# First norm and batch norm in steps of 14 node tiles, the rows shared by three engines

## The chip, the cores and the metric

One core of a Trainium2 chip. The metric is the device time of one execution in microseconds. Three executions of the kernel before gave 6759.16, 6772.4 and 6790.24 us: median 6772.4. The engines are TensorE (PE, its weight loads PEld), VectorE (DVE), ScalarE (ACT), GpSimd (POOL) and SyncE (SP); SP here only issues DMAs.

## The reference, cut to what matters

A graph network over 50,000 nodes with 64 features and 50,000 edges. Four residual blocks follow each other, each on the normalised rows of x. The change concerns the norm ahead of the first block, and what follows the attention block (batch norm over the nodes, residual sum, norm):

```
h = jnp.maximum(_layernorm(x, axis=-1), 0.0)
x = x + _L0_gnn_ref(h, deg_isqrt[:, None], L0_gnn_weight, L0_gnn_bias, src, dst)
...
    out = out.mean(axis=1) + bias
    mu = out.mean(axis=0)
    var = out.var(axis=0)
    out = gamma * (out - mu) * jax.lax.rsqrt(var + BN_EPS) + beta
    return jax.nn.relu(out)
x = x + _L2_gnn_ref(...)
h = jnp.maximum(_layernorm(x, axis=-1), 0.0)
```

`_layernorm` subtracts the mean of a row and divides by the square root of its variance plus 1e-5.

## The kernel before

The nodes are padded to 50,176, that is T = 392 tiles of 128. All of x stays in SBUF for the whole kernel (`x_sb`, 128 partitions x 392 tiles x 64 features, float32). HS = 7 tiles make a slice (56 slices, 224 KB each in DRAM), BODY = 14 tiles make a body (GI = 28 bodies). The kernel is a row of stages, each a block of one program per engine, and a stage begins when all engines and the DMAs of the one ahead are done: prepare, attention_weights, plan, **first_norm**, window_numbers, two layers, edge_rows, segment_max, attention, **batch_norm**, three typed layers. Between engines nothing but semaphores sets the order; within an engine the program order does, and a waiting instruction holds all behind it.

`first_norm` (L1792) works in slices through two slots of every small buffer. DVE's `variances` (L1857) takes the statistics of seven tiles and combines them to the variances; ACT's `root` (L1821) takes the square root; DVE's `scales` (L1869) takes the reciprocal, waits until ACT has used the slot's old scales, and writes scale and offset; ACT's `rows` (L1825) normalises seven tiles, one ACTIVATE each, waits for itself, and issues the store of the slice to `node_g` (L1836). The statistics go to rows of `ln` that ACT's `rows` doesn't read, so they are taken before that wait. Beside it POOL (L1806) and SP (L1814) copy a 4 KB window of the edge types and of the destinations for each slice, DRAM to DRAM.

`batch_norm` (L2577) also works in slices. SP loads 7 tiles of the attention's output, turned, as 64 partitions x 896 (`oT`, L2594), each as soon as its slot is free. DVE's `affine` (L2654) applies the batch norm's scale and offset to give `rT`; PE turns seven tiles into PSUM (L2615); DVE takes max(.,0) and adds `x_sb` into `xn` (L2663); POOL copies `xn` back to `x_sb` (L2604); `normalise` (L1764) takes statistics and scales, with the next `affine` in the middle; ACT's `rows_out` (L2625) does root, seven ACTIVATEs (L2632) and issues the store (L2636). So loads are issued by SP and stores by ACT, and the two don't wait for each other.

Of the kernel before, what the change touches and what calls it, by code (L numbers as in the profile page):

```python
# [4 lines left out]
P = 128  # L5
F = 64
HEADS = 4
HF = HEADS * F
HS = 7
# [16 lines left out]
def build_gnn(nc, a, out):  # L26
# [47 lines left out]
    with ctx:  # L74
# [1716 lines left out]

        def first_norm(tag):  # L1792
            with nc.cleanup_on_exit(), ExitStack() as c, nc.Block() as block:
                tb = lambda name, shape, dt=f32: c.enter_context(nc.sbuf_tensor(tag + name, shape, dt))
                two = lambda name: [nc.alloc_semaphore(f"{tag}{name}{s}") for s in range(2)]
                g = tb("g", [P, 2, HS, F]); bs = tb("bs", [P, 2, HS, 6]); ln = tb("ln", [P, 2, 8, HS])
                var_ok, sd_ok, ln_ok, g_ok, stored, go = two("var_ok"), two("sd_ok"), two("ln_ok"), two("g_ok"), two("stored"), nc.alloc_semaphore(tag + "go")

                copied, copied2 = nc.alloc_semaphore(tag + "copied"), nc.alloc_semaphore(tag + "copied2")
                window = lambda ap, at: ap[bass.ds(at, WR)].rearrange("(q p) -> q p", p=P)  # L1800

                @block.gpsimd
                def _(pool):
                    with nc.gpsimd.Fori(0, NS) as n:
                        begin = nc.gpsimd.value_load(starts[0:1, bass.ds(n, 1)], min_val=0, max_val=FRONT + NP)
                        pool.dma_start(window(type_win, n * WR), window(type_all, begin)).then_inc(copied2, 16)  # L1806
                    pool.wait_ge(copied2, 16 * NS)

                @block.sync
                def _(sp):  # L1810
                    with nc.sync.Fori(0, NS) as n:
                        begin = nc.sync.value_load(starts[0:1, bass.ds(n, 1)], min_val=0, max_val=FRONT + NP)
                        for to, of in ((dst_win, dst_all),):
                            sp.dma_start(window(to, n * WR), window(of, begin)).then_inc(copied, 16)  # L1814
                    sp.wait_ge(copied, 16 * NS)

                @block.scalar
                def _(act):
                    A = nc.scalar

                    def root(j, s):  # L1821
                        act.wait_ge(var_ok[s], j + 1)
                        A.activation(ln[:, s, 4, :], ln[:, s, 3, :], ACT.Sqrt, bias=eps[:, 0:1], scale=1.0 / F).then_inc(sd_ok[s], 1)

                    def rows(j, s, first):  # L1825
                        act.wait_ge(ln_ok[s], j + 1)
                        if not first:
                            act.wait_ge(stored[s], 16 * j)
                            A.sem_inc(go, 1)
                        for t in range(HS):  # L1830
                            ins = A.activation(g[:, s, t, :], x_sb[:, bass.ds(j * BODY + s * HS + t, 1), :].rearrange("p o f -> p (o f)"),
                                               ACT.Relu, bias=ln[:, s, 1, t:t + 1], scale=ln[:, s, 0, t:t + 1])
                        ins.then_inc(g_ok[s], 1)
                        act.wait_ge(g_ok[s], j + 1)
                        A.sem_inc(go, 1)
                        act.dma_start(tiles(node_g[bass.ds((j * BODY + s * HS) * P, HS * P), :]), g[:, s, :, :]).then_inc(stored[s], 16)  # L1836

                    def body(j, first, last):
                        root(j, 1)
                        rows(j, 0, first)  # L1840
                        if not last:
                            root(j + 1, 0)
                        rows(j, 1, first)
                    root(0, 0)
                    body(0, True, False)
                    with A.Fori(1, GI - 1) as j:
                        body(j, False, False)
                    body(GI - 1, False, True)
                    for s in range(2):
                        act.wait_ge(stored[s], 16 * GI)  # L1850

                @block.vector
                def _(dve):
                    v = nc.vector
                    L = lambda s, r: ln[:, s, r, :]

                    def variances(j, s):  # L1857
                        for t in range(HS):
                            v.bn_stats(bs[:, s, t, :], x_sb[:, bass.ds(j * BODY + s * HS + t, 1), :].rearrange("p o f -> p (o f)"))
                        v.drain()  # L1860
                        v.tensor_tensor(L(s, 7), bs[:, s, :, 1], bs[:, s, :, 4], ALU.add)
                        v.tensor_tensor(L(s, 2), bs[:, s, :, 1], bs[:, s, :, 4], ALU.subtract)
                        v.tensor_tensor(L(s, 3), bs[:, s, :, 2], bs[:, s, :, 5], ALU.add)
                        v.drain()
                        v.tensor_tensor(L(s, 2), L(s, 2), L(s, 2), ALU.mult)
                        v.drain()
                        v.scalar_tensor_tensor(L(s, 3), L(s, 2), F / 4.0, L(s, 3), ALU.mult, ALU.add).then_inc(var_ok[s], 1)

                    def scales(j, s, first):  # L1869
                        tl = bass.ds(j * BODY + s * HS, HS)  # L1870
                        dve.wait_ge(sd_ok[s], j + 1)
                        v.reciprocal(L(s, 5), L(s, 4))
                        v.drain()
                        if not first:
                            dve.wait_ge(g_ok[s], j)
                            v.sem_inc(go, 1)
                        v.tensor_tensor(L(s, 0), L(s, 5), norm[:, tl], ALU.mult)
                        v.drain()
                        v.scalar_tensor_tensor(L(s, 1), L(s, 7), -0.5, L(s, 0), ALU.mult, ALU.mult).then_inc(ln_ok[s], 1)

                    def body(j, first, last):
                        variances(j, 1)
                        scales(j, 0, first)
                        if not last:
                            variances(j + 1, 0)
                        scales(j, 1, first)
                    variances(0, 0)
                    body(0, True, False)
                    with v.Fori(1, GI - 1) as j:
                        body(j, False, False)  # L1890
                    body(GI - 1, False, True)


# [683 lines left out]
        def batch_norm(tag):  # L2577
            with nc.cleanup_on_exit(), ExitStack() as c, nc.Block() as block:
                tb = lambda name, shape, dt=f32: c.enter_context(nc.sbuf_tensor(tag + name, shape, dt))
                sm = lambda name: nc.alloc_semaphore(tag + name)  # L2580
                two = lambda name: [sm(f"{name}{s}") for s in range(2)]
                oT = tb("oT", [F, 2, HS * P]); rT = tb("rT", [F, 2, HS * P])
                xn = tb("xn", [P, 2, HS, F]); h = tb("h", [P, 2, HS, F])
                bs = tb("bs", [P, 2, HS, 6]); ln = tb("ln", [P, 2, 8, HS])
                loaded, r_ok, turned, x_ok, x_kept, var_ok, sd_ok, ln_ok, h_ok, stored, go = (
                    two("loaded"), two("r_ok"), two("turned"), two("x_ok"), two("x_kept"), two("var_ok"), two("sd_ok"), two("ln_ok"), two("h_ok"), two("stored"), sm("go"))

                @block.sync
                def _(sp):
                    def body(j, first):  # L2590
                        for s in range(2):
                            if not first:
                                sp.wait_ge(r_ok[s], j)
                            sp.dma_start(oT[:, s, :], gat_rows[:, bass.ds((j * BODY + s * HS) * P, HS * P)]).then_inc(loaded[s], 16)  # L2594
                    body(0, True)
                    with nc.sync.Fori(1, GI) as j:
                        body(j, False)

                @block.gpsimd
                def _(pool):  # L2600
                    with nc.gpsimd.Fori(0, GI) as j:
                        for s in range(2):
                            pool.wait_ge(x_ok[s], j + 1)
                            nc.gpsimd.tensor_copy(x_sb[:, bass.ds(j * BODY + s * HS, HS), :], xn[:, s, :, :]).then_inc(x_kept[s], 1)  # L2604

                @block.tensor
                def _(pe):
                    def body(j, first):
                        for s in range(2):
                            pe.wait_ge(r_ok[s], j + 1)  # L2610
                            if not first:
                                pe.wait_ge(x_ok[s], j)
                            pe.sem_inc(go, 1)
                            for t in range(HS):
# [117 lines left out]
```

## Time and profile before

| what | value |
|---|---|
| median of three executions | 6772.4 us |
| the profiled execution | 6746.68 us |
| its span in the trace | 6745.1 us |
| busy share of the span: PE, DVE, POOL, ACT | 65%, 52%, 42%, 33% |
| first_norm, from DVE's first statistics to the next stage's first DMA | 329.24 to 532.77 us |
| batch_norm, from the first load's issue to the next stage's first DMA | 4277.34 to 4518.16 us |

The profile is one execution, taken by the hardware profiler. A row of the timeline gives the start in us from the span's start, the duration in us, the engine (a "q" behind its name marks its instruction queue, which issues DMAs), the line of the kernel, the operation, output<-input, shape, how many merged instructions, and in brackets the idle time before them and what ended it.

### The profile page before, as it was taken

To read this page: it belongs to the slowest core of one execution; us is meant where nothing else is said; L and a number is where in the kernel's file an instruction comes from. 1 tells how busy PE (TensorE), PEld (TensorE's weight loads), DVE (VectorE), ACT (ScalarE), POOL (GpSimd) and SP (SyncE) were. 2 spreads that over 40 slices of the span, in tenths; PEclk is the share of its full clock that TensorE was granted. 3 is DMA by queue.
4 is the path that set the end of the run, shared out by engine and by line. 5 is a ranking of instruction groups with operands and counts; after the bars stand their busy time and mean duration, and the time that the engine had idled before them with its cause. 6 is when DMAs were issued, how large, how long until landed. Compare 5 with 4: busy or idle time off the path is not lost. (4 is left out here: it accounts for less than half of the span.)

```text
span 6745.1 us, 89039 instructions
## 1 busy us (share of the span) xinstructions
PE 4393.0 (65%) x26272; PEld 3765.7 (56%) x26272; DVE 3539.0 (52%) x9258; ACT 2200.7 (33%) x5554; POOL 2825.2 (42%) x2867
## 2 busy tenths in 40 slices
PE   6502565546666787776659999415777477757777
PEld 5402555536655454554447777315777467656677
DVE  8862555624444565665579999762323223323333
ACT  6572544513333232232225444551111111111111
POOL 0014554255543677776500000025554455545553
PEclk9855666667777787887779999656777677777777
DMA  6033666645654222222222222343444344434444
GB/s 171 6 68 82 145 144 141 134 92 126 127 116 104 63 66 66 66 68 62 50 42 55 53 52 55 81 95 80 97 93 98 69 92 96 92 81 90 96 93 91
DMA packets 1695961, 589.73 MB, mean 87 GB/s; under 512 B 1606839, under 2 KB 1626102, under 8 KB 1695498
## 3 DMA queue, kind: packets, MB, share of 16 engines
q1 hardware_dynamic: 1189958, 380.24, 25.6%
q10 hardware_dynamic: 416196, 116.81, 7.7%
q0 software_dynamic: 89600, 90.32, 6.7%
q8 instruction: 80, 1.31, 0.1%
q14 instruction: 127, 1.04, 0.0%
HBM read 378.26 MB, written 222.06 MB: 89 GB/s over the span
## 5 line engine op out<-in xcount | busy, mean ns | idle before, releaser
L1944 POOL DMA_INDIRECT early<-node_g,src_w x1176 | 1141.7, 971 | 1036.1 <-DMA edge_h<-early 583.8
L1944 POOL DMA_INDIRECT l1ring<-node_g,src_w x392 | 373.5, 953 | 444.7 <-DMA edge_h<-l1ring 243.0
L1091 POOL DMA_INDIRECT fscat<-node_g,early x392 | 439.2, 1120 | 263.5 <-issue 114.3
L1206 DVE TENSOR_TENSOR fslz<-bank,fsy 128x512 f32<-128x512 f32 x448 | 267.0, 621 | 497.6 <-issue 290.9
L1944 POOL DMA_INDIRECT l0ring<-node_g,src_w x392 | 375.4, 958 | 346.2 <-DMA edge_h<-l0ring 219.8
L2604 POOL COPY x_sb<-fbxn 128x448 f32 x56 | 31.5, 562 | 1140.0 <-DVE fbxn L2663 1140.0
L1093 POOL DMA_INDIRECT fscat<-node_g,early x392 | 433.9, 1107 | 128.2 <-issue 128.2
L1182 ACT ACTIVATE fsy<-bank 128x512 f32<-128x512 f32 x448 | 242.3, 544 | 737.1 <-remote 234.6
L2021 PE MATMUL bank<-l0S,l0msg 128*128 128x128 f32 x1568 | 297.8, 366 | 146.2 <-issue 97.6
L1141 PE MATMUL bank<-Wlr,fscatT 128*128 128x256 f32 x784 | 273.1, 433 | 171.6 <-ACT fscatT L1173 147.6
L2021 PE MATMUL bank<-l1S,l1msg 128*64 128x128 f32 x1568 | 300.6, 312 | 124.8 <-issue 124.2
L2021 PEld LDWEIGHTS bank<-l0S,l0msg 128*128 128x128 f32 x1568 | 279.8, 276 | 158.9 <-issue 153.6
L2390 PE MATMUL bank<-early,faS 128*128 128x256 f32 x1568 | 357.1, 386 | 0.0
L2390 PEld LDWEIGHTS bank<-early,faS 128*128 128x128 f32 x1568 | 296.1, 192 | 73.9 <-issue 35.2
L2021 PE MATMUL bank<-l5S,l5msg 128*128 128x128 f32 x1568 | 248.7, 323 | 123.2 <-issue 71.1
L2021 PE MATMUL bank<-l3S,l3msg 128*128 128x128 f32 x1568 | 245.0, 321 | 124.0 <-issue 79.2
L2021 PE MATMUL bank<-l4S,l4msg 128*128 128x128 f32 x1568 | 240.4, 316 | 114.5 <-issue 69.1
L2542 DVE SCALAR_TENSOR_TENSOR faagg<-bank,early,famine 128x64 f32<-128x64 f32 x1568 | 305.8, 276 | 6.2 <-ACT famine L2443 1.6
L2021 PEld LDWEIGHTS bank<-l1S,l1msg 128*64 128x64 f32 x1568 | 223.9, 161 | 150.7 <-issue 150.6
L2021 PEld LDWEIGHTS bank<-l5S,l5msg 128*128 128x128 f32 x1568 | 233.8, 236 | 130.0 <-issue 129.4
L2021 PEld LDWEIGHTS bank<-l3S,l3msg 128*128 128x128 f32 x1568 | 231.8, 234 | 128.1 <-issue 128.1
L2021 PEld LDWEIGHTS bank<-l4S,l4msg 128*128 128x128 f32 x1568 | 226.5, 229 | 120.7 <-issue 120.4
(328 smaller groups left out, 11365.2 us busy)
## 6 DMA issues: line engine op xcount, KB each, us to landing
node_g<-amax ACTq DMA_DIRECT2D x168, 224.0 KB
edge_h<-early SPq DMA_DIRECT2D x168, 224.0 KB
early<-node_g,src_w POOLq DMA_INDIRECT x1176
l0msg<-edge_a SPq DMA_DIRECT2D x56, 256.0 KB
l0msg<-edge_h SPq DMA_DIRECT2D x56, 256.0 KB
l1msg<-edge_h SPq DMA_DIRECT2D x56, 256.0 KB
alpha<-edge_h SPq DMA_DIRECT2D x56, 256.0 KB
l3win<-edge_h SPq DMA_DIRECT2D x56, 256.0 KB
```

Source lines behind the costliest of these rows:

```text
L1091: pool.indirect_dma_start(out=cat[:, s, t, 0:F], out_offset=None, in_=node_g, in_offset=bass.IndirectOffsetOnAxis(ap=src_i[:, col], axis=0 ...
L1093: pool.indirect_dma_start(out=cat[:, s, t, F:2 * F], out_offset=None, in_=node_g, in_offset=bass.IndirectOffsetOnAxis(ap=dst_i[:, col], ax ...
L1141: nc.tensor.matmul(to, catT[:, t * P:(t + 1) * P], Wlr[:, :], start=True, stop=False)
L1182: A.activation(y[:, g % 2, 0:t1 - t0, :], z_bank(g)[:, 0:(t1 - t0) * HF].rearrange("p (t c) -> p t c", c=HF), ACT.Copy, scale=SLOPE).then_ ...
L1206: v.tensor_tensor(lz[:, kind, t0:t1, :], z_bank(g)[:, 0:(t1 - t0) * HF].rearrange("p (t c) -> p t c", c=HF), y[:, g % 2, 0:t1 - t0, :], AL ...
L1944: pool.indirect_dma_start(out=ring[:, n % RING, t, :], out_offset=None, in_=table_in, in_offset=bass.IndirectOffsetOnAxis(ap=src_w[:, n * ...
L2021: ins = nc.tensor.matmul(to, msg[:, s, t + q, :], S[:, s, BAND * t + q, :], start=(q == 0 and not sage), stop=(q == BAND - 1))
L2390: ins = nc.tensor.matmul(bank[b][:, (t - t0) * HF:(t - t0 + 1) * HF], S[:, s, BAND * t + q, :], M[:, s, t + q, 0:HF], start=(q == 0), stop ...
L2542: ins = v.scalar_tensor_tensor(agg[:, s, t, h, :], bank[b][:, lo:lo + F], cc[:, 0, t, h:h + 1], mine[:, t, h, :], ALU.mult, ALU.add)
L2604: nc.gpsimd.tensor_copy(x_sb[:, bass.ds(j * BODY + s * HS, HS), :], xn[:, s, :, :]).then_inc(x_kept[s], 1)
```

## The change

In both stages everything goes in steps of 14 tiles, written out instead of looped, and the norm of the rows is divided: ACT does the first 9 (first_norm) or 8 (batch_norm) tiles of a step with one ACTIVATE each; for the other 5 or 6 POOL subtracts the mean and DVE does max(.,0) times scale. SP issues the stores. In first_norm SP also makes both window copies, two windows of each kind ahead of a store. In batch_norm ACT applies the affine with the Relu (14 tiles in one ACTIVATE), DVE adds PSUM to `x_sb` in place in two halves, and the copy back is gone.

```diff
+        def row_statistics(v, bs, ln, rows_of, mean_ok, var_ok):
+            L = lambda r: ln[:, r, :]
+            for t in range(BODY):
+                v.bn_stats(bs[:, t, :], rows_of(t))
+            v.drain()
+            v.tensor_tensor(L(0), bs[:, :, 1], bs[:, :, 4], ALU.add)
+            v.tensor_tensor(L(1), bs[:, :, 1], bs[:, :, 4], ALU.subtract)
+            v.tensor_tensor(L(2), bs[:, :, 2], bs[:, :, 5], ALU.add)
+            v.drain()
+            v.tensor_scalar(L(7), L(0), 0.5, None, ALU.mult).then_inc(mean_ok, 1)
+            v.tensor_tensor(L(1), L(1), L(1), ALU.mult)
+            v.drain()
+            v.scalar_tensor_tensor(L(3), L(1), F / 4.0, L(2), ALU.mult, ALU.add).then_inc(var_ok, 1)
...
         def first_norm(tag):
...
+                @block.gpsimd
+                    for j in range(GI):
+                        s = j % 2
+                        pool.wait_ge(mean_ok, j + 1)
+                        if j >= 2:
+                            pool.wait_ge(g_dve, j - 1)
+                        nc.gpsimd.tensor_tensor(d[:, s, :, :], x_sb[:, j * BODY + ACT_TILES:(j + 1) * BODY, :],
+                                                ln[:, s, 7, ACT_TILES:].unsqueeze(2).to_broadcast((P, REST, F)), ALU.subtract).then_inc(d_ok, 1)
+                @block.sync
...
+                    for j in range(GI):
+                        windows(2 * j)
+                        windows(2 * j + 1)
+                        sp.wait_ge(g_act, j + 1)
+                        sp.wait_ge(g_dve, j + 1)
+                        sp.dma_start(tiles(node_g[j * BODY * P:(j + 1) * BODY * P, :]), g[:, j % 2, :, :]).then_inc(stored[j % 2], 16)
+                @block.scalar
...
+                    def rows(j):
+                        s = j % 2
+                        act.wait_ge(ln_ok, j + 1)
+                        if j >= 2:
+                            act.wait_ge(stored[s], 16 * (j // 2))
+                        for t in range(ACT_TILES):
+                            ins = A.activation(g[:, s, t, :], x_sb[:, j * BODY + t, :], ACT.Relu, bias=ln[:, s, 6, t:t + 1], scale=ln[:, s, 5, t:t + 1])
+                        ins.then_inc(g_act, 1)
+                    root(0)
+                    for j in range(GI):
+                        if j + 1 < GI:
+                            root(j + 1)
+                        rows(j)
+                @block.vector
...
+                    def variances(j):
+                        if j >= 2:
+                            dve.wait_ge(g_act, j - 1)
+                        row_statistics(v, bs[:, j % 2, :, :], ln[:, j % 2, :, :], lambda t: x_sb[:, j * BODY + t, :], mean_ok, var_ok)
...
+                    def rows(j):
+                        s = j % 2
+                        dve.wait_ge(d_ok, j + 1)
+                        if j >= 2:
+                            dve.wait_ge(stored[s], 16 * (j // 2))
+                        v.scalar_tensor_tensor(g[:, s, ACT_TILES:, :], d[:, s, :, :], 0.0, ln[:, s, 5, ACT_TILES:].unsqueeze(2).to_broadcast((P, REST, F)), ALU.max, ALU.mult).then_inc(g_dve, 1)
+                    variances(0)
+                    for j in range(GI):
+                        if j + 1 < GI:
+                            variances(j + 1)
+                        scales(j)
+                        rows(j)
...
         def batch_norm(tag):
...
+                @block.sync
+                    def load(j):
+                        if j >= 2:
+                            sp.wait_ge(r_ok, j - 1)
+                        sp.dma_start(oT[:, j % 2, :], gat_rows[:, nodes_of(j)]).then_inc(loaded[j % 2], 16)
+                    def store(j):
+                        sp.wait_ge(h_act, j + 1)
+                        sp.wait_ge(h_dve, j + 1)
+                        sp.dma_start(tiles(node_g[nodes_of(j), :]), h[:, j % 2, :, :]).then_inc(stored[j % 2], 16)
+                    load(0)
+                    load(1)
+                    for j in range(GI):
+                        if j + 2 < GI:
+                            load(j + 2)
+                        store(j)
...
+                @block.scalar
+                    def affine(j):
+                        s = j % 2
+                        act.wait_ge(loaded[s], 16 * (j // 2 + 1))
+                        if j >= 2:
+                            act.wait_ge(turned, j - 1)
+                        A.activation(rT[:, s, :], oT[:, s, :], ACT.Relu, bias=bn_col[:, 1:2], scale=bn_col[:, 0:1]).then_inc(r_ok, 1)
...
+                    affine(0)
+                    affine(1)
+                    root(0)
+                    for j in range(GI):
+                        if j + 2 < GI:
+                            affine(j + 2)
+                        if j + 1 < GI:
+                            root(j + 1)
+                        rows(j)
+                @block.vector
...
+                    def variances(j):
+                        if j >= 2:
+                            dve.wait_ge(h_act, j - 1)
+                        row_statistics(v, bs[:, j % 2, :, :], ln[:, j % 2, :, :], lambda t: x_sb[:, j * BODY + t, :], mean_ok, var_ok)
...
+                    added(0)
+                    variances(0)
+                    for j in range(GI):
+                        if j + 1 < GI:
+                            added(j + 1)
+                            variances(j + 1)
+                        scales(j)
+                        rows(j)
```

What is cut is of the same form: batch_norm's POOL, its `rows` on ACT and DVE as in first_norm with 8 and 6 tiles, PE with 14 transposes into two banks, the last waits, and `scales` with its wait for the root.

## Rows read from the trace of the kernel before

**Rows 1.** Both stages: busy time by engine, TensorE's granted clock, DMA share, GB/s.
```profile
core 0: us, PE busy (x) PEld busy (x) DVE busy (x) ACT busy (x) POOL busy (x), PEclk, DMA share, GB/s
329.00:533.00 204.00, 0.00 (x0) 0.00 (x0) 123.88 (x840) 149.99 (x448) 27.79 (x57) 0.50 0.33 65
4277.00:4518.00 241.00, 54.62 (x392) 45.81 (x392) 187.10 (x896) 152.72 (x448) 31.49 (x56) 0.50 0.46 107
```
**Rows 2.** Timeline of first_norm: ACT over two slices, and the end.
```profile
421.31 0.30 ACT L1823 ACTIVATE n0ln<-n0ln,eps 128x7 f32<-128x7 f32 x1 [0.74 <-ACT n0g L1831]
421.53 2.43 ACT L1831 ACTIVATE n0g<-x_sb,n0ln 128x64 f32 x7
424.20 0.38 ACTq L1836 DMA_DIRECT2D node_g<-n0g  x1
...
428.36 0.30 ACT L1823 ACTIVATE n0ln<-n0ln,eps 128x7 f32<-128x7 f32 x1 [0.74 <-ACT n0g L1831]
...
529.34 0.39 ACTq L1836 DMA_DIRECT2D node_g<-n0g  x1
532.77 0.35 SPq L1713 DMA_DIRECT2D wn_winr<-dst_win  x1
```
**Rows 3.** Timeline of first_norm's head: DVE's chain for one slice, SP's copies.
```profile
329.24 0.98 DVE L1859 BATCH_NORM_STATS2 n0bs<-x_sb 128x6 f32<-128x64 f32 x7 [3.97 <-PEq L1606]
330.31 0.17 DVE L1861 TENSOR_TENSOR n0ln<-n0bs 128x7 f32<-128x7 f32 x1
...
330.44 14.60 SPq L1814 DMA_DIRECT2D dst_win<-dst_rows  x9
...
331.05 0.98 DVE L1859 BATCH_NORM_STATS2 n0bs<-x_sb 128x6 f32<-128x64 f32 x7
...
333.16 0.20 DVE L1872 RECIPROCAL n0ln<-n0ln 128x7 f32<-128x7 f32 x1
...
333.87 2.43 ACT L1831 ACTIVATE n0g<-x_sb,n0ln 128x64 f32<-128x64 f32 x7 [0.29 <-DVE n0ln L1879]
```
**Rows 4.** Groups by line and shape: busy us, mean ns of one, idle before.
```profile
L2632 ACT ACTIVATE fbh<-fbxn,fbln 128x64 f32<-128x64 f32 x392 | 135.9, 427 | 31.1 <-DVE fbln L1783 31.1
L2460 ACT ACTIVATE faoT<-bank,o_col 64x512 f32<-64x512 f32 x56 | 38.0, 678 | 13.6 <-PE bank L2414 13.3
L2460 ACT ACTIVATE faoT<-bank,o_col 64x384 f32<-64x384 f32 x56 | 32.3, 576 | 35.1 <-PE bank L2414 34.9
L2604 POOL COPY x_sb<-fbxn 128x448 f32 x56 | 31.5, 562 | 1140.0 <-DVE fbxn L2663 1140.0
```
**Rows 5.** Timeline of the hand-over from attention, and of batch_norm's head and end.
```profile
4264.99 0.58 ACT L2460 ACTIVATE faoT<-bank,o_col 64x384 f32<-64x384 f32 x1 [0.53 <-PE bank L2414]
...
4265.59 5.44 SPq L2357 DMA_DIRECT2D gat_rows<-faoT  x2
...
4277.34 29.34 SPq L2594 DMA_DIRECT2D fboT<-gat_rows  x10
4280.78 0.74 DVE L2654 TENSOR_SCALAR fbrT<-fboT,bn_col 64x896 f32<-64x896 f32 x1 [4.71 <-DMA fboT<-gat_rows]
4281.64 1.74 PEld L2615 LDWEIGHTS bank<-ident,fbrT 64*128 64x128 f32 x14 [12.38 <-issue]
...
4281.70 0.74 DVE L2654 TENSOR_SCALAR fbrT<-fboT,bn_col 64x896 f32<-64x896 f32 x1 [0.18 <-DMA fboT<-gat_rows]
4282.68 0.62 DVE L2663 SCALAR_TENSOR_TENSOR fbxn<-bank,x_sb 128x448 f32<-128x448 f32 x1 [0.24 <-PE bank L2615]
...
4507.95 0.62 DVE L2663 SCALAR_TENSOR_TENSOR fbxn<-bank,x_sb 128x448 f32<-128x448 f32 x1
...
4514.70 0.38 ACTq L2636 DMA_DIRECT2D node_g<-fbh  x1
4518.16 1.12 SPq L1984 DMA_DIRECT2D l3Wpad<-in_L_gnn_Ws  x2
```
**Rows 6.** DMA view of 4276 to 4520 us: packets by queue, issues with landing.
```profile
q10 hardware_dynamic: 51072, 12.85, 26.3%
q1 hardware_dynamic: 4560, 12.87, 19.2%
...
node_g<-fbh ACTq DMA_DIRECT2D x56, 224.0 KB, 2.4
```
**Rows 7.** The line of batch_norm's loads: min/median/max ns of an issue, first and last start.
```profile
L2594 SPq DMA_DIRECT2D fboT<-gat_rows x56: 468/487/592, 4277.3 to 4495.1; - x56
```

More of the change, by code:

```diff
@@ L1794, in first_norm @@
                 tb = lambda name, shape, dt=f32: c.enter_context(nc.sbuf_tensor(tag + name, shape, dt))
[L1795 to L1799, printed above, removed]
+                sm = lambda name: nc.alloc_semaphore(tag + name)
@@ L1809, in _, with windows @@
                 @block.sync
                 def _(sp):
[L1811 to L1813 removed]
+                    def windows(n):
+                        begin = nc.sync.value_load(starts[0:1, n:n + 1], min_val=0, max_val=FRONT + NP)
+                        for to, of in ((dst_win, dst_all), (type_win, type_all)):
@@ L1817, in _ @@
+                    sp.wait_ge(copied, 32 * NS)
+                    for s in range(2):
+                        sp.wait_ge(stored[s], 16 * (GI // 2))
                 @block.scalar
@@ L1819, in _ @@
                     A = nc.scalar
[L1821 to L1850, printed above, removed]
+                    def root(j):
+                        act.wait_ge(var_ok, j + 1)
+                        A.activation(ln[:, j % 2, 4, :], ln[:, j % 2, 3, :], ACT.Sqrt, bias=eps[:, 0:1], scale=1.0 / F).then_inc(sd_ok, 1)
@@ L1864, in variances @@
                         v.drain()
[L1865 to L1891, printed above, removed]
+                        v.scalar_tensor_tensor(L(j, 6), L(j, 0), -0.5, L(j, 5), ALU.mult, ALU.mult).then_inc(ln_ok, 1)
@@ L2580, in batch_norm @@
                 sm = lambda name: nc.alloc_semaphore(tag + name)
[L2581 to L2586, printed above, removed]
+                many = lambda name: [sm(f"{name}{s}") for s in range(2)]
@@ L2588, in _ @@
+                nodes_of = lambda j: slice(j * BODY * P, (j + 1) * BODY * P)
                 @block.sync
                 def _(sp):
[L2590 to L2597, printed above, removed]
+                    def load(j):
[12 more added lines that the diff above has]
+                        store(j)
+                    for s in range(2):
+                        sp.wait_ge(stored[s], 16 * (GI // 2))
@@ L2606, in _ @@
                 @block.tensor
                 def _(pe):
[L2608 to L2614, printed above, removed]
-                                ins = nc.tensor.transpose(bank[s][:, t * F:(t + 1) * F], rT[:, s, t * P:(t + 1) * P], ident[0:F, 0:F])
-                            ins.then_inc(turned[s], 1)
@@ new lines, in root, with rows @@
+                    def root(j):
+                        act.wait_ge(var_ok, j + 1)
+                        A.activation(ln[:, j % 2, 4, :], ln[:, j % 2, 3, :], ACT.Sqrt, bias=eps[:, 0:1], scale=1.0 / F).then_inc(sd_ok, 1)
+                    def rows(j):
+                        s = j % 2
+                        act.wait_ge(ln_ok, j + 1)
+                        if j >= 2:
+                            act.wait_ge(stored[s], 16 * (j // 2))
+                        for t in range(ACT_TILES):
+                            ins = A.activation(h[:, s, t, :], x_sb[:, j * BODY + t, :], ACT.Relu, bias=ln[:, s, 6, t:t + 1], scale=ln[:, s, 5, t:t + 1])
+                        ins.then_inc(h_act, 1)
```

113 lines of the change are left out of this document (54 added, 59 removed).

## The prediction

> **What bounds it now.** I read three views in this order. The windows of both stages [rows 1] show that no engine is full: ACT is busy 150 of 204 us in first_norm, DVE 187 of 241 us in batch_norm. DMA runs at a third to a half, and TensorE's granted clock is 0.50 in both, its lower level (1.2 GHz); it has little or nothing to do there. So each stage is a chain of hand-overs, and what counts is the period of the chain. The timeline of first_norm [rows 2] gives that period: one root to the same root two slices later is 428.36 - 421.31 = 7.05 us per 14 tiles. It is ACT's own: seven ACTIVATEs take 2.43 us, then ACT waits for itself, issues the store and only then takes the next root. DVE's statistics run beside it. In batch_norm [rows 5] DVE's sums stand at 4282.68 (first) and 4507.95 (55th step on), 8.19 us per 14 tiles, and that is DVE's chain of affine, sum, statistics and scales. Its loads are seldom seen: SP has them two slices ahead. The last view is DMA [rows 6, 7]: what a load and a store cost in engine time and to land.
>
> **First norm, by steps.** The decisive edit is one line: `variances(j)` now waits for ACT's rows j-2, since it writes all rows of the `ln` slot that ACT reads. In program order DVE does variances(j+1), scales(j), rows(j), and ACT's rows(j) need scales(j). So variances(j+1) start when ACT's rows(j-1) end, and ACT's rows(j) start when scales(j) are done: the two engines take turns. Price of a turn [rows 3]: seven statistics to the first combining op 330.31 - 329.24 = 1.07 us, seven more at (0.98 - 0.22)/6 = 0.127 us (0.22 is one of them, an estimate from the pitch), so 1.96; the combining ops 331.05 - 330.31 = 0.74, and one more for the mean at half a 0.17 us op, 0.09; together 2.79. Reciprocal to the first ACTIVATE 333.87 - 333.16 = 0.71. Nine ACTIVATEs: the first 0.427 [rows 4], each more (2.43 - 0.427)/6 = 0.334 [rows 2], so 3.10. A wake-up 0.04. Period 6.64 us against 7.05. The loop's register work and ACT's store issue are gone, but half of what ACT saves goes to the turn-taking.
> Head: two variances and one scales, 6.29, then rows(0), 9.4. Then 26 periods, 172.6; the last rows need no variances, 3.1. End: before, issue of the last store to the next stage took 532.77 - 529.34 = 3.43 us; a store of 14 tiles costs twice the DMA time. That is from rows 6: 26.3% of 16 engines over 244 us for 56 stores, 18.3 engine-us each, 1.15 us on 16 engines, so 1.15 more. Sum 9.4 + 172.6 + 3.1 + 4.7 = 189.8 us against 532.77 - 329.24 = 203.5: **-13.7 us**.
> SP's 112 copies cost 14.60/9 = 1.62 us each in its loop [rows 3]; four a step make 6.5 us at that, just inside 6.64, and less without the loop; a late store would only matter two steps later. POOL loses its copies and gets one subtraction, not above 0.8 us (twice the rate of its copy, 0.562 x 320/448 x 2 [rows 4]); it has a whole turn for it. DVE's own rows, 320 elements, are below the 0.62 us of its 448-element sum [rows 5] and run beside ACT's 3.1 us.
>
> **Batch norm, by steps.** The same turn would cost 2.79 + 0.45 + eight ACTIVATEs 2.77 + 0.04 = 6.05 us, well under 8.19. DVE's two in-place sums (2 x 0.62) and its rows lie beside ACT's part; the deleted POOL copy was never on the path. What sets the period is another thing: **the load has been put behind the store on SP**. SP does load(j+2), store(j), load(j+3), store(j+1). Store(j) waits for ACT's rows(j). So load(j+3) is issued only after rows(j) end, and the very next thing on ACT is affine(j+3), which needs it. Nothing of ACT is left to cover it; root and rows(j+1) queue behind the affine. What ACT sees from the end of rows(j):
> - SP wakes: 4264.99 + 0.58 = 4265.57 to 4265.59 [rows 5], 0.03 us; issues the store, then the load, about 0.45 us apart [rows 7].
> - The load lands. Known: 448 KB of loads with nothing ahead, issue to use, 4281.70 - 4277.34 = 4.36 us; 224 KB, 3.44 us [rows 5]. A load of 14 tiles takes 2 x 0.84 = 1.7 us of all 16 engines (19.2% of 16 x 244 us over 56 loads [rows 6]), the store ahead 2.3 us. A small store lands in 2.4 us with 1.15 of it transfer, so 1.25 are fixed; a small load has 2.6 fixed. Both through the same engines: 4.0 us of transfer plus 1.25 to 2.6, 5.2 to 6.6 us after the store's issue. If the store costs the load nothing, 0.45 + 4.2 = 4.65 us. I take 5.8, the middle of the first pair, since rows 6 shows each transfer using all the engines; bounds 4.65 and 6.5.
> - The affine on ACT, 64 x 1792. The rows nearest are 512 and 384 elements [rows 4]: (678 - 576)/128 = 0.80 ns per element, so 0.43 + 1728 x 0.80 ns = 1.8 us.
> - Root, 421.53 - 421.31 = 0.22 us [rows 2], eight rows 2.77, waits 0.1.
> Period 0.03 + 5.8 + 1.8 + 0.22 + 2.77 + 0.1 = 10.7 us against 8.19; at the bounds 9.6 and 11.4. Meanwhile the transposes (14 in 1.8 us [rows 5]), sums and variances are ready: affine, transposes and sums end near the end of rows, and 3.2 us of variances and scales fit in the load's 5.8.
> Head: load 4.3, affine 1.8, transposes 1.8, sums 1.3, two variances, sums again and scales, rows: about 19.5 us. Then 25 periods, 267.5; two last steps without a load, 6.1 + 2.8; end 4518.16 - 4514.70 + 1.15 = 4.6. Sum 300.5 against 240.8: **+59.7 us** (9.6: +32; 11.4: +77).
>
> **Sum.** +59.7 - 13.7 = +46 us. On the profiled execution that is 6746.7 + 46 = 6792.7; this execution lies 25.7 us under the median of the three, and the forecast is given on the median: 6772.4 + 46 = **6818 us**. Written-out code costs nothing here as long as instructions arrive; attention is written out too, with idle times put down to "issue" that are fractions of a microsecond.
>
> **Rivals.**
> (a) **VectorE and GpSimd get in each other's way.** POOL's subtraction starts when the mean is there, just when DVE is in the short ops of variances and scales, which in first_norm are on the path. If DVE stood still for what is left of it, at most 0.8 us and some 0.6 after its start-up, first_norm would gain 28 x 0.6 = 17 us: total 6835. Against it: POOL's copy runs beside the statistics in the trace, but no row has a two-input op of DVE beside it, so the price lies between 0 and 0.8; I took 0 because the copy is the nearest row. In batch_norm DVE has the cover of the load.
> The Trainium skill ("SBUF — State Buffer", section "SBUF: two separate sides") speaks for (a): the pair of ports that both use is an exclusive lock for a whole instruction, between a GpSimd op and a DVE op with two SBUF inputs. No run here shows it yet; by it the sum would be that of (a).
> (b) **The load lands at the lower bound** (ring order costs it nothing): batch_norm +32, total +18 or 6790, within noise.
> (c) **The load is covered after all**, and the turn of 6.05 us is the period: batch_norm 19.5 + 25 x 6.05 + 8.9 + 4.6 = 184 us, -57, total 6702. That decides below a landing of 3.9 us after the store's issue, where the total is zero (period 8.8). The 3.44 us for a load half this size with nothing ahead, and the program order, speak against it.
>
> **Chances.** Forecast (landing 5.2 to 6.5, no lock) 0.5; (a) 0.25; (b) 0.2; (c) 0.05. Half a per cent, 34 us, is about what can be told from no change. The forecast and (a) are slower than that, (b) is within it. Faster 0.05, same 0.2, slower 0.75. The range runs from (b), 6788, to the upper landing bound with half of (a), 6772 + 63 + 17 = 6852.
>
> **What would show it.** In batch_norm ACT idle about 5.8 us a step ahead of the affine, ended by the DMA of the load; the load's issue right behind the store's; stage near 300 us. In first_norm DVE idle about 2.5 us a step, ended by ACT's rows; stage near 190 us; the norm's short DVE ops stretched or delayed if (a) holds. Wrong if ACT's affine doesn't wait for the load, or if first_norm takes less than 180 us.

## The result, and the profile after

| what | before | after |
|---|---|---|
| median of four executions each | 6765.78 us | 6825.7 us (6818.17 to 6844.76) |
| ratio, 95% interval | | 1.0115 [1.0084, 1.0145] |
| the profiled execution; its span | 6746.68; 6745.1 us | 6818.17; 6815.7 us |
| first_norm | 203.5 us | 536.95 - 328.97 = 208.0 us |
| batch_norm | 240.8 us | 4590.76 - 4284.78 = 306.0 us |
| the stages between the two | 3744.6 us | 3747.8 us |

Slower, as forecast. The forecast was 6818 us, 46 us or 0.7% more. The recorded ratio says 1.15%; the two medians of the table differ by 59.9 us, 0.9%. The fourth execution of the kernel before gave 6730.64 us. Of the 70.6 us by which the span grew, first_norm has 4.5 and batch_norm 65.2; 1 us is left for everything else. The total came out near the forecast although first_norm, which was to gain, lost.

The windows of both stages after the change, with the columns of [rows 1]:

```profile
core 0: us, PE busy (x) PEld busy (x) DVE busy (x) ACT busy (x) POOL busy (x), PEclk, DMA share, GB/s
328.90:537.00 208.10, 0.00 (x0) 0.00 (x0) 114.17 (x672) 94.94 (x280) 20.26 (x29) 0.50 0.32 65
4284.70:4590.80 306.10, 49.09 (x392) 43.86 (x392) 146.83 (x700) 132.77 (x280) 23.22 (x28) 0.50 0.37 84
```

Every engine now does less: ACT 95 us instead of 150 in first_norm, DVE 147 instead of 187 in batch_norm. Both stages are longer all the same. That is the pattern of a chain of hand-overs: work was taken away, and more waiting came in.

First_norm's timeline, one step in the middle and the end (compare [rows 2, 3]):

```profile
339.50 1.87 DVE L1795 BATCH_NORM_STATS2 n0bs<-x_sb 128x6 f32<-128x64 f32 x14 [2.75 <-ACT n0g L1860]
...
342.14 0.72 POOL L1826 TENSOR_TENSOR n0d<-x_sb,n0ln 128x320 f32<-128x320 f32 x1 [6.47 <-DVE n0ln L1801]
342.21 0.68 DVE L1804 SCALAR_TENSOR_TENSOR n0ln<-n0ln 128x14 f32<-128x14 f32 x1
342.81 0.23 DVE L1881 RECIPROCAL n0ln<-n0ln 128x14 f32<-128x14 f32 x1
...
343.57 3.09 ACT L1860 ACTIVATE n0g<-x_sb,n0ln 128x64 f32<-128x64 f32 x9 [0.34 <-DVE n0ln L1885]
...
346.69 1.87 DVE L1795 BATCH_NORM_STATS2 n0bs<-x_sb 128x6 f32<-128x64 f32 x14 [2.75 <-ACT n0g L1860]
...
525.60 4.73 ACT L1860 ACTIVATE n0g<-x_sb,n0ln 128x64 f32<-128x64 f32 x14
...
531.44 0.50 SPq L1834 DMA_DIRECT2D type_win<-type_rows  x1
532.05 0.52 SPq L1841 DMA_DIRECT2D node_g<-n0g  x1
536.95 0.34 SPq L1713 DMA_DIRECT2D wn_winr<-dst_win  x1
```

The step is 346.69 - 339.50 = 7.19 us. It divides as forecast: statistics and variances up to the reciprocal 3.31, reciprocal to ACT's first row 0.76, nine rows 3.09, wake-up 0.03. The turns are plain to see: DVE's statistics wait 2.75 us, ended by ACT's rows, and start 0.03 us after them. Only the first piece is off (2.79 forecast), and the row at 342.21 says why: an operation on 14 numbers a partition takes 0.68 us, nearly as long as POOL's subtraction beside it (0.72), and ends 0.03 us after it. At the end ACT's last rows are done at 530.33, but the last store is issued at 532.05, behind the last step's four copies on SP.

The source row of that operation in first_norm (ns: min/median/max):

```profile
L1804 DVE SCALAR_TENSOR_TENSOR n0ln<-n0ln x28: 392/679/681, 331.7 to 522.9; 128x14 f32<-128x14 f32 x28
```

It is long in all 28 steps, where its neighbours of the same size take 0.17.

Batch_norm's timeline, one step (compare [rows 5]):

```profile
4398.95 1.88 ACT L2649 ACTIVATE fbrT<-fboT,bn_col 64x1792 f32<-64x1792 f32 x1 [6.08 <-DMA fboT<-gat_rows]
...
4400.93 2.74 ACT L2661 ACTIVATE fbh<-x_sb,fbln 128x64 f32<-128x64 f32 x8
...
4403.70 0.37 SPq L2609 DMA_DIRECT2D node_g<-fbh  x1
...
4404.12 0.84 SPq L2604 DMA_DIRECT2D fboT<-gat_rows  x1
...
4409.74 1.88 ACT L2649 ACTIVATE fbrT<-fboT,bn_col 64x1792 f32<-64x1792 f32 x1 [6.06 <-DMA fboT<-gat_rows]
```

Rows end at 4403.67, the store is issued at 4403.70, the load at 4404.12, and 6.06 us after the rows ACT takes the affine, released by the load. The step is 10.79 us. The waits of the stage, in total us, times, longest:

```profile
ACT fbrT L2649 <- DMA fboT<-gat_rows: 159.1, 26, 6.4
```

That is 26 waits of 6.1 us on average, 159 of the stage's 306 us.

### The profile page after: what moved, and what is told of

Same layout as the page of the kernel before. It is cut to its first block and busy times, and to the rows that moved or that the text cites. A ratio compares the mean times of both kernels' runs of the same rounds, so it can differ in the third digit from the quotient of the medians.

```text
span 6815.7 us, 85267 instructions
## 1 busy us (share of the span) xinstructions
PE 4423.5 (65%) x26272; PEld 3788.3 (56%) x26272; DVE 3488.1 (51%) x8894; ACT 2126.4 (31%) x5218; POOL 2812.6 (41%) x2810
## 5 line engine op out<-in xcount | busy, mean ns | idle before, releaser
L1951 POOL DMA_INDIRECT l1ring<-node_g,src_w x392 | 371.7, 948 | 469.0 <-DMA edge_h<-l1ring 253.8
L2626 POOL TENSOR_TENSOR fbd<-x_sb,fbln 128x384 f32<-128x384 f32 x28 | 23.2, 829 | 1203.0 <-DVE fbln L1801 1203.0
L1182 ACT ACTIVATE fsy<-bank 128x512 f32<-128x512 f32 x448 | 242.6, 544 | 731.2 <-remote 208.0
```

The source lines that it names most:

```text
L1182: A.activation(y[:, g % 2, 0:t1 - t0, :], z_bank(g)[:, 0:(t1 - t0) * HF].rearrange("p (t c) -> p t c", c=HF), ACT.Copy, scale=SLOPE).then_ ...
L1951: pool.indirect_dma_start(out=ring[:, n % RING, t, :], out_offset=None, in_=table_in, in_offset=bass.IndirectOffsetOnAxis(ap=src_w[:, n * ...
L2626: nc.gpsimd.tensor_tensor(d[:, s, :, :], x_sb[:, j * BODY + ACT_TILES:(j + 1) * BODY, :], ln[:, s, 7, ACT_TILES:].unsqueeze(2).to_broadcas ...
```

## The experiments

Each ratio is the recorded one, over the kernel before on the same chip, with its 95% interval; the quotient of the two medians differs from it by 0.0026 at most. The kernel before had medians of 6704, 6698, 6771 and 6709 us in the four sets of runs, so only ratios are compared between sets. Stage lengths come from the traces, cut as in the table above: first_norm 203.5 and batch_norm 240.8 before, 208.0 and 306.0 after. The expectations were written after the traces of before and after had been compared, so the long operation beside POOL had been seen by then; whether POOL was its cause, and what each wait is worth, was open.

**1 and 2. One stage at a time.** The kernel before with the changed `first_norm` alone, and with the changed `batch_norm` alone: of the diff of the change, 1 takes `row_statistics` and all of `first_norm`, 2 takes `row_statistics` and all of `batch_norm`.

> The kernel before with first_norm alone changed. Both theories of the trace after the change say that this stage costs a little: 208.0 us there against 203.5 before, so the total is 4.5 us over the kernel before, not to be told from it. If the forecast's sum were right (no standstill of VectorE), the stage would take 190 us and the total 14 us less.

> The kernel before with batch_norm alone changed. If the loss is this stage's own, it takes 306 us against 241 and the total is 65 us (1.0%) over the kernel before. The rival is that part of the loss comes from stages behind it or from the two parts together: then the total is off from 65 us by more than 20 us with the stage still at 306.

Measured: first_norm alone 1.0021 [0.9998, 1.0045], stage 208.0 us; batch_norm alone 1.0129 [1.0092, 1.0165], stage 307.8 us. By the stage lengths the two parts don't touch each other (208.0 and 306.0 us with both). First_norm's share can't be told from nothing by the total; its trace tells it. The total of batch_norm alone is 62 to 111 us over the kernel before, too wide to rule out 20 us of loss elsewhere; in its trace the stages between the two took 3738 us against 3745 before, and what follows batch_norm 2202 against 2227, so no loss shows there.

**3. The load one step further ahead.** Is the place of the load on SP the cause?

```diff
                     load(1)
+                    load(2)
                     for j in range(GI):
-                        if j + 2 < GI:
-                            load(j + 2)
+                        if j + 3 < GI:
+                            load(j + 3)
                         store(j)
```

> The changed kernel; SyncE issues the load of step j+3 ahead of the store of step j instead of behind the store's wait, so nothing of ScalarE is between. If the exposed load is the cause, ScalarE's 6.08 us of idle time ahead of the affine goes, and what bounds next is the taking of turns of ScalarE's rows and VectorE's statistics: about 6.6 us a step against 10.8 (first_norm's 7.2 less one row tile and one scaling op), the stage near 200 us, the total 105 us below the changed kernel and some 40 us below the kernel before. Rival: the affine on ScalarE, 1.8 us, or the DMA engines bound the step anyway; then the step stays over 8.5 us.

Measured: 0.9961 [0.9939, 0.9983], batch_norm 203.6 us. Its timeline:

```profile
4308.94 1.86 ACT L2650 ACTIVATE fbrT<-fboT,bn_col 64x1792 f32<-64x1792 f32 x1
...
4309.06 1.87 DVE L1795 BATCH_NORM_STATS2 fbbs<-x_sb 128x6 f32<-128x64 f32 x14 [1.27 <-ACT fbh L2662]
...
4311.77 0.78 DVE L1804 SCALAR_TENSOR_TENSOR fbln<-fbln 128x14 f32<-128x14 f32 x1
...
4315.66 1.86 ACT L2650 ACTIVATE fbrT<-fboT,bn_col 64x1792 f32<-64x1792 f32 x1
```

The affine has no idle time before it any more, and the step is 6.72 us. What sets it now is first_norm's mechanism: the statistics wait for ACT's rows, and the 0.78 us operation is on the path (the prediction's turn of 6.05 us had it at 0.17). With 306.0 - 203.6 = 102 us back the changed kernel beats the one before, by a few tenths of a per cent.

**4. Order alone.** Here the load still waits for ACT's rows, as in the change, but is issued ahead of the store. It takes the store off the load's way and leaves the load uncovered. The edit stands on top of that of experiment 3.

```diff
                     for j in range(GI):
+                        sp.wait_ge(h_act, j + 1)
                         if j + 3 < GI:
                             load(j + 3)
                         store(j)
```

> The changed kernel; the load still waits for ScalarE's rows, but it is issued ahead of the store instead of behind it. If the store ahead of it in the queue delays the load (the forecast took 5.8 us to land instead of 4.65), ScalarE's idle time falls from 6.08 to about 4.4 us, the step from 10.8 to 9.1 us, the stage by some 45 us. If only the place of the wait counts and the queue costs nothing, the gain is the 0.4 us of one issue a step, 11 us.

Measured: 1.0051 [1.0032, 1.007], batch_norm 271.3 us.

```profile
4407.37 0.45 SPq L2604 DMA_DIRECT2D fboT<-gat_rows  x1
4407.91 0.54 SPq L2609 DMA_DIRECT2D node_g<-fbh  x1
4411.82 1.88 ACT L2651 ACTIVATE fbrT<-fboT,bn_col 64x1792 f32<-64x1792 f32 x1 [4.48 <-DMA fboT<-gat_rows]
```

This step has the shortest wait of the stage. All of them together:

```profile
ACT fbrT L2651 <- DMA fboT<-gat_rows: 124.3, 26, 6.4
```

That is 4.78 us a wait instead of 6.12. Over 25 steps the load landed 4.67 us after its issue in the median (4.45 to 4.93), against 5.62 in the changed kernel (5.46 to 5.85) and the 4.36 us that [rows 5] gave for 448 KB of loads. So of the 102 us between the change and experiment 3, the store ahead in the queue is 35 and the missing cover 68.

**5. GpSimd starts later.** Is it POOL's subtraction that holds DVE's short operation in first_norm?

```diff
-                        pool.wait_ge(mean_ok, j + 1)
+                        pool.wait_ge(ln_ok, j + 1)
```

> The changed kernel; in first_norm GpSimd's subtraction waits for the finished scales instead of for the mean, so it runs beside ScalarE's rows, when VectorE has only its own rows left and 2.7 us of idle time. If GpSimd's instruction holds up VectorE's two-input operation (0.68 us instead of 0.17), the step falls from 7.20 to 6.65 us and the stage from 208 to 193 us, the forecast's value. If the operation is slow for another reason, its 14 columns say, nothing changes.

Measured: 1.0085 [1.0052, 1.0118], first_norm 194.4 us.

```profile
405.15 1.87 DVE L1795 BATCH_NORM_STATS2 n0bs<-x_sb 128x6 f32<-128x64 f32 x14 [1.83 <-ACT n0g L1860]
...
407.87 0.17 DVE L1804 SCALAR_TENSOR_TENSOR n0ln<-n0ln 128x14 f32<-128x14 f32 x1
407.96 0.23 DVE L1881 RECIPROCAL n0ln<-n0ln 128x14 f32<-128x14 f32 x1
...
408.77 0.72 POOL L1826 TENSOR_TENSOR n0d<-x_sb,n0ln 128x320 f32<-128x320 f32 x1 [5.97 <-DVE n0ln L1885]
...
411.84 0.35 DVE L1795 BATCH_NORM_STATS2 n0bs<-x_sb 128x6 f32<-128x64 f32 x2 [1.83 <-ACT n0g L1860]
```

The totals don't tell this kernel from the change (1.0115); the stage does. The operation is back at 0.17 us and the step at 6.69, against 6.64 forecast without a standstill. POOL's own time didn't change (0.72), only what it coincides with: DVE now waits for it, with time to spare.

**6. The wait where it is needed.** The changed `variances` waits for ACT's rows, though ACT reads only the scales. Moving that wait to `scales` ends the turns.

```diff
                     def variances(j):
-                        if j >= 2:
-                            dve.wait_ge(g_act, j - 1)
...
                     def scales(j):
                         dve.wait_ge(sd_ok, j + 1)
+                        if j >= 2:
+                            dve.wait_ge(g_act, j - 1)
```

> The changed kernel; in first_norm the wait for ScalarE's rows stands ahead of the scales, as before the change, and no longer ahead of the statistics. If the taking of turns bounds the step, VectorE's 2.75 us of idle time go and the step falls from 7.20 to about 4.6 us: VectorE's own chain of 4.4 us or SyncE's four window copies and store, 4.6 us in the trace. The stage takes about 140 us, 66 us less. Rival: the stores or GpSimd bound it soon after, and the step stays over 6 us.

Measured: 1.0006 [0.9989, 1.0023], first_norm 146.3 us, a little over what was expected.

```profile
400.30 1.86 DVE L1795 BATCH_NORM_STATS2 n0bs<-x_sb 128x6 f32<-128x64 f32 x14
...
401.33 0.52 SPq L1841 DMA_DIRECT2D node_g<-n0g  x1
...
405.06 3.09 ACT L1860 ACTIVATE n0g<-x_sb,n0ln 128x64 f32<-128x64 f32 x9 [1.03 <-DMA node_g<-n0g]
405.48 1.86 DVE L1795 BATCH_NORM_STATS2 n0bs<-x_sb 128x6 f32<-128x64 f32 x14
...
406.12 0.53 SPq L1841 DMA_DIRECT2D node_g<-n0g  x1
```

The statistics don't wait any more. The step is 5.2 us here, and a new wait has come: ACT's rows for the store of two steps ago. Over the whole stage the stores are issued 4.85 us apart (28 from 338.1 to 469.0). SP is the likely cause: its four copies and a store fill the 406.12 - 401.33 = 4.79 us from one store to the next; experiment 11 tests it. So the turns cost first_norm 208.0 - 146.3 = 61.7 us, far more than the standstill.

**7. Both stages mended.** The edits of experiments 3 and 6, the latter in both stages.

> The changed kernel with both cures: the wait ahead of the scales in both stages, and the load issued a step ahead in batch_norm. By the theory first_norm takes 140 us, and batch_norm's step falls to VectorE's chain, sums 1.25, statistics and variances 3.3, scales 0.35, rows 0.5, together 5.4 us, with ScalarE at 4.9: the stage about 170 us. The total is some 130 us (2.0%) below the kernel before. Rival: the DMA engines, 4.0 us of work a step, or hand-overs not seen so far keep batch_norm's step over 6.5 us, and the total at best 90 us below.

Measured: 0.9839 [0.9815, 0.9862]; first_norm 146.3, batch_norm 182.4 us, where 170 were expected. The step is 5.9 us, with 0.23 us of waiting for the load.

**8. And without the standstill.** As 7, with POOL waiting for the scales in both stages, and DVE's rows of step j-1 put behind the statistics of step j+1, so that DVE doesn't wait for POOL.

```diff
-                        pool.wait_ge(mean_ok, j + 1)
+                        pool.wait_ge(ln_ok, j + 1)
...
                 v.bn_stats(bs[:, t, :], rows_of(t))
+            if between is not None:
+                between()
             v.drain()
...
-                            variances(j + 1)
+                            variances(j + 1, (lambda: rows(j - 1)) if j >= 1 else None)
                         scales(j)
-                        rows(j)
```

> As the kernel with both cures; besides, GpSimd waits for the scales and VectorE's rows of step j-1 stand behind the statistics of step j+1, so that GpSimd runs beside one-input operations of VectorE. If only two-input operations are held up, batch_norm's step loses 0.6 us more, to about 4.9, ScalarE's own; first_norm stays at SyncE's 4.6 us. The total is some 15 us below the kernel with both cures. If the statistics are held up too, their 14 take longer than 1.87 us and nothing is gained.

Measured: 0.984 [0.9813, 0.9868]; 145.4 and 201.7 us. A miss: batch_norm lost 19 us. Its timeline:

```profile
4297.71 2.74 ACT L2666 ACTIVATE fbh<-x_sb,fbln 128x64 f32<-128x64 f32 x8
...
4302.48 0.54 DVE L2708 SCALAR_TENSOR_TENSOR fbh<-fbd,fbln 128x384 f32<-128x384 f32 x1
...
4303.10 0.37 SPq L2613 DMA_DIRECT2D node_g<-fbh  x1
...
4303.52 0.84 SPq L2608 DMA_DIRECT2D fboT<-gat_rows  x1
...
4309.34 1.88 ACT L2654 ACTIVATE fbrT<-fboT,bn_col 64x1792 f32<-64x1792 f32 x1 [2.06 <-DMA fboT<-gat_rows]
```

ACT's rows are done at 4300.45, but DVE's only at 4303.02. The store waits for both, and the load stands behind that store: ACT waits 2.06 us for it. The fault of the change had come back in a smaller form.

**9 and 10. Loads two steps ahead.** Kernels 7 and 8, each with this edit:

```diff
                     load(2)
+                    load(3)
                     for j in range(GI):
-                        if j + 3 < GI:
-                            load(j + 3)
+                        if j + 4 < GI:
+                            load(j + 4)
                         store(j)
```

> The kernel with both cures (both_waits_ahead, batch_norm 182.4 us), the load of step j+4 issued ahead of the store of step j, so a load has two steps to land. There ScalarE still waits 0.23 us for a load ahead of each affine and VectorE 0.3 us for the transposes behind it; both go, and the step falls from 5.9 to VectorE's chain of 5.6 us, the stage to about 174 us, the total by 8 us.

> The kernel without the standstill (no_standstill, batch_norm 201.7 us), the load issued another step ahead. In its trace ScalarE waits up to 2.06 us for the load, since the shorter step leaves the load less time behind the store. If that is why taking the standstill away gave nothing, the stage falls from 201.7 to about 160 us (a step of 5.0 us, ScalarE's and VectorE's own work) and the total is 2.6% below the kernel before. Rival: GpSimd beside VectorE's sums costs what the standstill cost; then the stage is not below 174 us.

Measured: 9: 0.9836 [0.9818, 0.9855], batch_norm 178.6 us. 10: 0.9806 [0.979, 0.9823], 176.1 us. After the first load none is waited for, yet the step is still 5.7 us in 10, long and short in turn:

```profile
4300.75 0.31 ACT L2659 ACTIVATE fbln<-fbln,eps 128x14 f32<-128x14 f32 x1 [0.29 <-DVE fbln L1806]
...
4306.95 0.31 ACT L2659 ACTIVATE fbln<-fbln,eps 128x14 f32<-128x14 f32 x1 [1.25 <-DVE fbln L1806]
...
4307.41 0.83 POOL L2632 TENSOR_TENSOR fbd<-x_sb,fbln 128x384 f32<-128x384 f32 x1 [5.37 <-DVE fbln L2702]
4307.55 1.16 DVE L2689 TENSOR_TENSOR x_sb<-bank,x_sb 128x448 f32<-128x448 f32 x2 [0.21 <-PE bank L2643]
...
4312.19 0.31 ACT L2659 ACTIVATE fbln<-fbln,eps 128x14 f32<-128x14 f32 x1 [0.29 <-DVE fbln L1806]
```

The stage is not below the 174 us of the expectation's rival, that GpSimd beside VectorE's sums costs what the standstill did; yet the trace speaks against that rival: two sums take 1.16 us beside POOL's subtraction, as long as without it (1.16 in the change, 1.15 in experiment 3). ACT's root waits for DVE's variance. The trace suggests a ring over two steps of 4312.19 - 4300.75 = 11.4 us (affine, transposes, sums, statistics and variance, root, rows, the next affine but one); that is read from the timeline, and no run took it apart. If it is so, it explains why the removed standstill brought 2.5 us, hardly more than the stage's scatter between executions, and not the 14 expected.

**11. SP relieved.** Kernel 10 with the windows of the edge types copied on POOL's queue again.

```diff
 pool:
+                        for n in (2 * j, 2 * j + 1):
+                            begin = nc.gpsimd.value_load(starts[0:1, n:n + 1], min_val=0, max_val=FRONT + NP)
+                            pool.dma_start(window(type_win, n * WR), window(type_all, begin)).then_inc(copied2, 16)
 sync:
-                        for to, of in ((dst_win, dst_all), (type_win, type_all)):
-                            sp.dma_start(window(to, n * WR), window(of, begin)).then_inc(copied, 16)
+                        sp.dma_start(window(dst_win, n * WR), window(dst_all, begin)).then_inc(copied, 16)
...
```

> As no_standstill_load_early; in first_norm GpSimd makes the copies of the edge types again, as before the change. In the last traces SyncE's four copies and a store take 4.8 to 5.2 us a step, and ScalarE and VectorE wait for the store of two steps ago. If SyncE bounds this stage, the step falls to VectorE's chain of about 4.0 us and the stage from 145 to about 122 us. Rival: the copies on GpSimd (1.6 us each before, now behind its subtraction) hold back the subtraction, and the step stays above 4.6 us.

Measured: **0.9749 [0.9732, 0.9765]**, 6606.64 us; by the ratios the fastest kernel of this study, faster than the kernels before and after; first_norm 121.6 us.

```profile
401.87 1.86 DVE L1795 BATCH_NORM_STATS2 n0bs<-x_sb 128x6 f32<-128x64 f32 x14
401.99 3.09 ACT L1866 ACTIVATE n0g<-x_sb,n0ln 128x64 f32<-128x64 f32 x9 [0.36 <-DVE n0ln L1891]
402.04 0.72 POOL L1829 TENSOR_TENSOR n0d<-x_sb,n0ln 128x320 f32<-128x320 f32 x1 [0.53 <-DVE n0ln L1891]
...
405.74 1.86 DVE L1795 BATCH_NORM_STATS2 n0bs<-x_sb 128x6 f32<-128x64 f32 x14
```

The step is 3.87 us, 3.09 of it ACT's rows, and DVE goes from one operation to the next without a wait. So it was SP that held the step near 5 us. The two stages are 147 us shorter than before, while the interval gives 159 to 181 us; the rest lies outside them and isn't explained. The untouched stages between took 3713 us in the profiled execution of kernel 7 and, on another chip, 3769 to 3782 us in those of 9, 10 and 11, so single totals say little about it.

**12. The store on another queue.** The changed kernel, but in batch_norm ACT issues the store itself; SP has no stores left there and issues the load at the same moment, when ACT's rows are done. Does the load suffer from the store's place in SP's queue, or from its bytes?

```diff
                     def rows(j):
...
+                        act.wait_ge(h_act, j + 1)
+                        act.wait_ge(h_dve, j + 1)
+                        act.dma_start(tiles(node_g[nodes_of(j), :]), h[:, s, :, :]).then_inc(stored[s], 16)
```

> The changed kernel; in batch_norm ScalarE issues the store, on its own queue, and SyncE issues the load at the same moment, when ScalarE's rows are done. With the load ahead of the store on one queue ScalarE's idle time ahead of the affine was 4.5 us, with the load behind it 6.1 us. If the place in the queue made that difference, it is about 4.5 us less the store's issue on ScalarE here, and the stage 270 us or less. If the two transfers share the DMA engines and that costs the load its time, the load lands 5.5 us or more after ScalarE's rows, and the stage stays over 285 us.

Measured in one execution: batch_norm 278.3 us, between the two expectations.

```profile
4406.30 10.27 SPq L2604 DMA_DIRECT2D fboT<-gat_rows  x2
4406.31 0.40 ACTq L2661 DMA_DIRECT2D node_g<-fbh  x1
...
4411.38 1.88 ACT L2645 ACTIVATE fbrT<-fboT,bn_col 64x1792 f32<-64x1792 f32 x1 [5.10 <-DMA fboT<-gat_rows]
```

And the waits of the stage:

```profile
ACT fbrT L2645 <- DMA fboT<-gat_rows: 130.9, 27, 6.4
```

The load is there 5.08 us after its issue in this step, 4.91 in the median of 25 (4.68 to 5.47). Single steps scatter by more than the effect, so the medians count: 4.67 us with the store 0.54 us behind the load (experiment 4), 4.91 with the store beside it on another queue, 5.62 with the store ahead on the same queue. The stages say the same: 271.3, 278.3 and 306.0 us. Of the 35 us between experiment 4 and the change, the store at the same moment costs 7, and its place ahead of the load in the queue 28; of these, 0.42 us a step, some 11 us, is the time of the store's issue. The 7 us rest on one execution of each kernel, and the same stage differed by up to 2 us between executions (306.0 in the change, 307.8 in experiment 2).

## Why the prediction was right

**Batch_norm: right, term by term.** Forecast +59.7 us, measured +65.2. The load behind the store sets the period (experiments 3 and 4), ACT idles 6.1 us where 5.8 was taken between bounds of 4.65 and 6.5, affine 1.88 (1.8), rows 2.74 (2.77), step 10.79 (10.7). The method that found it was to write SP's program order down and ask of each transfer what it stands behind; no row of before showed that wait. The load landed 4409.74 - 4403.70 = 6.04 us after the store's issue, within the forecast 5.2 to 6.6, not at the 4.65 us of rival (b). But the model behind it, both transfers in full one after the other, is not shown: it adds 2.3 us for the store ahead, where the runs have 6.04 - 4.67 = 1.4, of which 0.42 is the issue. The middle of the range came close partly by luck. The turns were rightly put below the load's wait, and came to light once it was gone.

**First_norm: the mechanism right, the sign wrong.** Forecast -13.7 us, measured +4.5. The turns cost what was worked out: without the standstill the step is 6.69 against 6.64 (experiment 5). Two terms failed:
- *"the price lies between 0 and 0.8; I took 0 because the copy is the nearest row"*. Rival (a) was true. The operation that takes two inputs from SBUF stood still until POOL was done: 0.5 us a step, 208.0 - 194.4 = 13.6 us (experiment 5), where the rival had 17. The nearest row was a poor guide, since it was a different kind of operation: DVE's statistics read one input, and they run at full speed beside POOL here too (experiment 11, 1.86 us), as do the sums with one input in PSUM (experiment 10, 1.16 us for two). By the Trainium skill ("SBUF — State Buffer", section "SBUF: two separate sides") it is a lock held for a whole instruction against DVE operations with two SBUF inputs; the trace now agrees, with 0.68 us beside a POOL operation of 0.72, and 0.79 beside one of 0.83.
- *"a late store would only matter two steps later"*. For the last store there are no two steps. It came 532.05 - 530.33 = 1.7 us after the rows, behind the copies, and what follows the stage waits for it. Experiments 6 and 11 show how little room SP had: once the turns are gone it is the bound, until two of its four copies are taken away.

That leaves some 3 of the 18 us between the forecast 189.8 and the measured 208.0; no run took them apart.

In batch_norm the same standstill, 0.6 us a step, cost nothing, as forecast, while the load covered it; with the cover gone it was on the path (experiment 3).

**The sum.** Forecast +46, +63 with rival (a); the spans gave +70.6. On the median of four the difference is 59.9 us, and the forecast of 6818 lies 8 us below the measured 6825.7. That nearness is in part luck. The two underestimates, 18 us in first_norm and 5.5 in batch_norm, make 24 us by the traces. The forecast was counted from the median of three, 6772.4 us; counted from the median of four, 6765.78, it would have been 6812 and 14 us low, and the executions' scatter hid the rest. The case that came true, slower in batch_norm with rival (a) in first_norm, had been given a chance of 0.25, half of the forecast's own.

Two slips of the sum changed little: the end of first_norm is put at 4.7 us where its terms, 3.43 and 1.15, make 4.6, and the upper end of the range, 6772 + 63 + 17, holds all of rival (a)'s 17 us and not half.

## What to carry to other kernels

When stores move to the queue that also loads, write out that queue's order and ask of each load which wait it stands behind; issuing it one step earlier was worth 102 us here, its place before or behind the store 35, of which only 7 remained when the store went out on another engine's queue at the same moment. Place a wait at the first instruction that overwrites what the other engine reads, not at the head of the helper that will do so: that alone was worth 62 us in first_norm. And once two engines hand over in turns, any short operation on that path counts in full, also one that is short only while GpSimd is idle.

## What the runs showed that wasn't expected

- A DVE operation on 128 x 14 numbers with two SBUF inputs took 0.68 and 0.79 us beside a POOL subtraction, against 0.17 alone; 14 statistics took 1.87 us either way.
- SP issued the same load in 0.84 us right behind a store, in 0.45 us ahead of it.
- A 448 KB load landed 4.67 us (median of 25) after its issue with a store of that size behind it on the queue, 4.91 with the store beside it on another queue, and 5.62 with the store ahead.
- Two DVE sums of 448 elements, one input in PSUM and one in SBUF, took 1.16 us beside a POOL subtraction, as long as without it.
- GpSimd's subtraction of a broadcast mean took 0.72 us for 320 elements and 0.83 for 384, so an added element costs less (1.7 ns) than the total divided by the elements suggests (2.2 ns).
